# Weighing the values in a gated attention layer: turned probabilities as the stationary operand

## The diff under test

The weighing's operands change places: the turned probabilities (128 by 128 per head) are stationary and 17 columns of values (16 and the column of ones) move. Each result then lies with queries on the partitions, in one 32-column place per head. The copy os, the turns of turn_out and their semaphores go, VectorE reads the result where it lies, and a batch's result is added to X one round after its scores instead of two. Two later uses of PSUM banks 6 and 7 are exchanged.

```diff
@@ -348,9 +345,9 @@
         N_SMALL = 4
         EARLY = NB - 2
         TURNED = (bank[0], bank[3], bank[0], bank[1])
-        ROUTED = (bank[2], bank[6])
+        ROUTED = (bank[2], bank[7])
         BASE = (bank[4], bank[5], bank[0], bank[1])
-        GATES = (bank[3], bank[7])
+        GATES = (bank[3], bank[6])
         FIRST = 2
         N_CLEAR = NE * TE // 8 + -(-NT // 8)
 
@@ -662,8 +659,6 @@
                 pe.wait_ge(xn_done, b + 1)
                 if b > 0:
                     pe.wait_ge(qh_done, b)
-                if b >= 4:
-                    pe.wait_ge(attn_done, b - 3)
                 for c in range(2):
                     last = pe.transpose(TB[:, c * P:(c + 1) * P], xn[b % 2][:, c * P:(c + 1) * P], ident[:, :])
                 last.then_inc(q_turned, 1)
@@ -683,23 +678,13 @@
                 if r == 0:
                     pe.wait_ge(va_done, b + 1)
                     if b > 0:
-                        pe.wait_ge(os_done, b)
+                        pe.wait_ge(out_step, b * 2)
                 pe.wait_ge(pt_done, b * NG + r + 1)
                 for j in range(G):
                     h = 8 * (j // 2) + 2 * r + j % 2
-                    last = pe.matmul(OB[32 * j:32 * j + 32, r * P:(r + 1) * P], va[b % 2][:, h, :], pt[r % 2][:, j, :],
+                    last = pe.matmul(OB[:, h * OH:h * OH + HD + 1], pt[r % 2][:, j, :], va[b % 2][:, h, 0:HD + 1],
                                      start=True, stop=True, skip_group_check=True)
                 last.then_inc(pv_done, 1)
-
-            def turn_out(b):
-
-                pe.wait_ge(os_done, b + 1)
-                pe.wait_ge(qh_done, min(b + 4, NB))
-                if b > 0:
-                    pe.wait_ge(attn_done, b)
-                for k in range(NG):
-                    last = pe.transpose(TB[:, k * P:(k + 1) * P], os_[:, k, :], ident[:, :])
-                last.then_inc(o_turned, 1)
 
             pairs = [0]
 
@@ -722,7 +707,7 @@
                 last.then_inc(h_turned, 1)
 
             turn_query(0)
-            for b in range(NB + 2):
+            for b in range(NB + 1):
                 if b < NB:
                     score(b)
                 if b + 1 < NB:
@@ -730,9 +715,6 @@
                 if 1 <= b <= NB:
                     turn_probs(b - 1, 0)
                     turn_probs(b - 1, 1)
-                if b >= 2:
-                    turn_out(b - 2)
-                if 1 <= b <= NB:
                     weigh_values(b - 1, 0)
                     turn_probs(b - 1, 2)
                     weigh_values(b - 1, 1)
@@ -960,12 +942,6 @@
                 act.activation(pt[r % 2][:, :, :], PTB[r % 2][:, :].rearrange("p (g s) -> p g s", g=G),
                                ACT.Copy).then_inc(pt_done, 1)
 
-            def copy_out(b):
-                act.wait_ge(pv_done, (b + 1) * NG)
-                if b > 0:
-                    act.wait_ge(o_turned, b)
-                act.activation(os_[:, :, :], OB[:, :].rearrange("p (r s) -> p r s", r=NG), ACT.Copy).then_inc(os_done, 1)
-
             def exponent(b, half):
                 act.wait_ge(shifted, 2 * b + half + 1)
                 some = pr[:, half * 8:(half + 1) * 8, :]
@@ -1004,8 +980,6 @@
                     exponent(b, 0)
                 else:
                     copy_pair(TURNED[0], HT[:, 0:2, :, :])
-                if b > 0:
-                    copy_out(b - 1)
                 if b < NB:
                     exponent(b, 1)
                 if b + 2 < NB:
@@ -1135,7 +1109,7 @@
             await_deviations()
 
 
-            TB = bank[7]
+            OB = bank[6]
 
             def query(b):
 
@@ -1163,16 +1137,11 @@
                     ins.then_inc(out_step, 1)
                     dve.wait_ge(out_step, b * 2 + k)
 
-                dve.wait_ge(o_turned, b + 1)
-                o = TB[:, :].rearrange("p (r c o d) -> p c r o d", r=NG, c=2, o=2)
-                then(1, dve.reciprocal(rsum[:, :].rearrange("p (c r o) -> p c r o", c=2, r=NG), o[:, :, :, :, HD]))
-
-                for c in range(2):
-                    ins = dve.tensor_tensor(on[:, c * P:(c + 1) * P].rearrange("p (r o d) -> p r o d", r=NG, d=HD),
-                                            o[:, c, :, :, 0:HD],
-                                            rsum[:, c * 8:c * 8 + 8].rearrange("p (r o) -> p r o", r=NG).unsqueeze(3).broadcast_to([P, NG, 2, HD]),
-                                            ALU.mult)
-                then(2, ins)
+                dve.wait_ge(pv_done, (b + 1) * NG)
+                o = OB[:, :].rearrange("p (h d) -> p h d", d=OH)
+                then(1, dve.reciprocal(rsum[:, :], o[:, :, HD]))
+                then(2, dve.tensor_tensor(on[:, :].rearrange("p (h d) -> p h d", d=HD), o[:, :, 0:HD],
+                                          rsum[:, :].unsqueeze(2).broadcast_to([P, NH, HD]), ALU.mult))
                 dve.scalar_tensor_tensor(out=X[:, b, :], in0=on[:, :], scalar=tg[:, 0:1], in1=X[:, b, :], op0=ALU.mult,
                                          op1=ALU.add).then_inc(attn_done, 1)
 
@@ -1207,14 +1176,13 @@
                     dve.wait_ge(tanh_done, 1)
                 if b < 2:
                     next_statistics(range(4 + 2 * b, 6 + 2 * b))
-                if b >= 2:
-                    add_attention(b - 2)
-            dve.wait_ge(stats_done, EARLY)
-            add_up(range(EARLY))
+                if b >= 1:
+                    add_attention(b - 1)
+                if b == EARLY:
+                    dve.wait_ge(stats_done, EARLY)
+                    add_up(range(EARLY))
             await_deviations()
-            norm(range(0, 2))
-            add_attention(NB - 2)
-            norm(range(2, 4))
+            norm(range(0, 4))
             add_attention(NB - 1)
             dve.wait_ge(stats_done, NB)
             add_up(range(EARLY, NB))
```

More of the change, by code:

```diff
@@ L146, in flamingo_two_layers @@
         mx = sb("mx", [P, NH])
-        os_ = sb("os", [P, NG, P])
         on = sb("on", [P, DM])
@@ L245, in flamingo_two_layers @@
         pv_done = sem("pv_done")
-        os_done = sem("os_done")
-        o_turned = sem("o_turned")
         attn_done = sem("attn_done")
```

## The computation

```python
# x: (8, 128, 256), ctx: (8, 128, 256), everything float32
q, k, v = heads(layernorm(x)), heads(ctx), heads(ctx)    # 16 heads of 16
scores  = einsum('bhqd,bhkd->bhqk', q, k) * 0.25, masked where key > query
p       = exp(scores - max(scores))
out     = einsum('bhqk,bhkd->bhqd', p / sum(p), v)
x       = x + tanh(g_xattn[0]) * out
```

## Baseline

| what | before |
|---|---|
| median of 3 runs | 350.06 us (349.97 to 351.19) |
| profiled execution, its own time | 347.58 us |
| profiled execution, span of the trace | 345.4 us |
| TensorE busy | 306.7 us, 89% of the span |
| VectorE busy | 227.6 us, 66% |
| ScalarE busy | 127.2 us, 37% |
| chain that ended last | PE 62%, DVE 12%, ACT 7%, POOL 6%, issue 5%, DMA 5% |

### Its profile

How to read it: one execution, slowest core, us unless ns; L and a number is a source line. 1 busy time by engine, 2 the same in 40 slices (tenths; PEclk the granted TensorE clock), 3 DMA queues, 4 the chain that set the end, 5 groups by cost and what they waited for, 6 DMA issues and landing times.

```text
span 345.4 us, 7021 instructions
## 1 busy us (share of the span) xinstructions
PE 306.7 (89%) x2003; PEld 238.2 (69%) x2004; DVE 227.6 (66%) x484; ACT 127.2 (37%) x222; POOL 221.4 (64%) x228
## 2 busy tenths in 40 slices
PE   4989889888999959687888999999999999999861
PEld 1455555576878848445357888888888888888751
DVE  4899898888798998956524454455455544554554
ACT  2377787763330021022023434343334434343410
POOL 6699972414667849573604399989799998303662
PEclk9999999999999999995899999999999999999995
DMA  5862299999933000471311335353526260101426
GB/s 159 261 220 92 82 329 343 347 343 341 324 109 146 2 0 0 194 265 46 121 47 31 95 126 182 113 176 119 206 81 228 91 228 30 46 30 32 134 85 194
DMA packets 35445, 51.78 MB, mean 150 GB/s; under 512 B 3328, under 2 KB 29920, under 8 KB 35040
## 3 DMA queue, kind: packets, MB, share of 16 engines
q1 hardware_dynamic: 28832, 28.44, 25.6%
q0 software_dynamic: 6016, 20.98, 17.4%
q10 hardware_dynamic: 576, 2.10, 1.6%
HBM read 33.91 MB, written 17.59 MB: 149 GB/s over the span
## 4 chain that ended last, share of the span: by engine, by line
PE 62%; DVE 12%; ACT 7%; POOL 6%; issue 5%; DMA 5%; SPq 1%; POOLq 1%; DVEq 0%; ACTq 0%
PE pair L893 25%; PE scores L893 9%; PE scores L899 7%; PE pair L678 4%; ACT pr L972 3%; DVE z L1279 2%; POOL sorted_x L561 2%; DMA X<-in_x 2%; POOL gy L605 2%; PE bank L690 2%; DVE pr L1157 1%; PE scores L799 1%; PE pair L799 1%; PE pair L769 1%; PE pair L801 1%
## 5 line engine op out<-in xcount | busy, mean ns | idle before, releaser
L893 PE MATMUL pair<-s2h,h1h 128*128 x92 | 38.1, 414 | 1.4 <-issue 1.4
L545 POOL TENSOR_TENSOR kv<-CT 128x512 f32<-128x512 f32 x32 | 32.8, 1046 | 8.3 <-PE pair L801 5.8
L893 PE MATMUL pair<-s2h,h1l 128*128 x92 | 36.0, 392 | 0.0
L893 PE MATMUL pair<-s2l,h1h 128*128 x92 | 35.9, 390 | 0.0
L1058 ACT ACTIVATE a<-a 128x512 f32<-128x512 f32 x23 | 14.6, 633 | 50.0 <-DVE a L1440 50.0
L1440 DVE TENSOR_TENSOR a<-pair,B 128x512 f32<-128x512 f32 x23 | 15.9, 692 | 23.5 <-PE pair L893 23.5
L1069 ACT ACTIVATE a<-a 128x512 f32<-128x512 f32 x23 | 14.5, 632 | 42.0 <-DVE a L1462 42.0
L993 ACT ACTIVATE HN<-X,mrs,rstd 128x256 f32<-128x256 f32 x20 | 10.5, 589 | 51.8 <-POOL mrs L465 51.8
L893 PE MATMUL pair<-s3h,h2h 128*128 x92 | 26.2, 285 | 2.4 <-DVE h2l L1426 2.4
L501 POOL TENSOR_TENSOR s2l<-raw,s2h 128x2048 fp32r<-128x2048 f32 x6 | 27.7, 4617 | 0.5
L899 PE MATMUL scores<-ident,a 128*128 128x128 f32 x184 | 25.3, 276 | 1.6 <-ACT a L1058 1.1
(11 more groups left out here) (220 smaller groups left out, 833.6 us busy)
## 6 DMA issues: line engine op xcount, KB each, us to landing
raw<-in_w POOLq DMA_DIRECT2D x16, 512.0 KB, 3.9
raw<-in_w POOLq DMA_DIRECT2D x8, 1024.0 KB, 6.0
sorted_x<-zeros SPq DMA_DIRECT2D x8, 1024.0 KB, 10.3
xg<-sorted_x SPq DMA_DIRECT2D x23, 128.0 KB, 2.0
sorted_y<-yt SPq DMA_DIRECT2D x23, 128.0 KB, 1.7
B<-kernels SPq DMA_DIRECT2D x1, 2048.0 KB, 9.6
sorted_y<-zeros SPq DMA_DIRECT2D x2, 1024.0 KB, 10.7
B<-in_b ACTq DMA_DIRECT2D x1, 2048.0 KB, 7.1
```

Of the source, the lines that this page charges most:

```text
L545: pool.tensor_tensor(o, kk.unsqueeze(3).broadcast_to(shape), kk.unsqueeze(2).broadcast_to(shape), ALU.mult).then_inc(kv_done, 1)
L893: last = pe.matmul(o, a[:, j, :], w[:, bass.ds(e % 2, 1), j, :].rearrange("p o n -> p (o n)"), start=(j == 0 and m == 0), stop=(j == n_k - ...
```

## Timing with the edit

The changed kernel takes 366.04 us, the median of four runs (359.9 to 368.84), against 350.01 us (349.14 to 351.19) before. Forecast were 354.3 us, and at most 357.3.

The account below looks back on a forecast made before the run. The prediction took TensorE to bound each attention round, at 7.9 us: 0.7 more in 7 rounds, about +5 us, less about 0.8 in the last, gives +4.2 and 354.3 us, between 350.8 and 357.3.

Parts of the forecast that it names:

- the turns of the result and its copy lie on the path: Attention rounds: the removed turns, 0.44 us, and ScalarE's removed copy, 0.59 us, were said to lie on the chain of waits.
- a weighing that stays cheap: Attention: stationary loads hide, a weighing stays near 0.4 us, 0.9 us a round gained, about 343 us; chance of faster 0.10.
- A weighing at 0.86 us instead of 0.36: Attention: eight passes at 107 ns, priced from the logits, replace 0.36 us; four weighings add 2.0 us to a round.
- TensorE becomes the bound, 7.9 us a round: Attention rounds: TensorE's work rises from 6.47 to 8.0 us and sets the pace; 7.9 us taken against 7.19.
- The last round gives back 0.8 us: End of attention: nothing is copied or turned after the last weighing, which returns about 0.8 us.
- 0.7 more in each of 7 rounds: Attention: the step that adds the longer rounds into about +5 us for the kernel.

## Afterwards

### Why the prediction was wrong

**The main cause.** The kernel became slower for two reasons, both in the attention's weighing. Its passes load 128 stationary columns instead of 32, which makes TensorE the bound of every round; and with only 17 columns moving under each load, TensorE's clock falls to half again and again. With 128 columns moving over the same loads and with the same waits, the clock stayed at 1.00 through the attention, and the kernel took 357.51 us, 2.3% over the kernel before (1.0170 to 1.0282). That is the price of the passes in the new schedule; against the same schedule with the old operands (348.11 us) it is 9.4 us. The changed kernel took 359.9 to 372.8 us in eight runs, so the clock cost by estimate 2 to 15 us beyond that (359.9 - 357.51 and 372.75 - 357.51), though its passes are slightly shorter. The two shortest of the eight lie at the edge of the other kernel's scatter (356.28 to 360.37), the other six above it. The prediction had the first reason and not the second.

**That the turns of the result and its copy lie on the path: right, but their removal was worth about half of what was priced.** They were priced at 0.44 and 0.59 us a round. With the old operands of the weighing kept in the new schedule, and the variances taken as late as before, the kernel took 345.86 us, 1.2% under the kernel before. With the variances early, as the change has them, it took 348.11 us. The prediction's figure for a weighing that stays cheap, about 343 us, was too low by 3 to 5 us: it took 0.9 us a round, but a round fell from 7.19 to 6.70 us only, where maxima, shift and scores follow each other on VectorE and TensorE.

**A weighing at 0.86 us instead of 0.36: right at full clock.** It came from 107 ns a pass in the logits, whose 128 stationary columns meet 8 moving ones. The trace after has 0.80 us for eight passes, and 3.59 for the four weighings of a full-clock round (1.04, 0.80 and 1.75 for the last two) where 3.44 was priced. The Trainium skill (TensorE: Matmul & The Clock Gate, section "Step-by-step: what each phase is for") says that the time of a stationary load scales with its column count. This case's traces agree in direction and not in proportion: a load shows 109 ns with 32 columns and 192 with 128 (medians), and eight passes take 0.36 and 0.80 us, in spite of 17 moving columns instead of 128.

**TensorE becomes the bound, 7.9 us a round: right at full clock, with 8.09 measured.** The attention stage at full clock (length times mean granted clock, an estimate) is 68 us against 62.9 before, 5 us more; the forecast for the whole kernel was 4.2.

**The last round gives back 0.8 us: not seen.** With 128 columns moving, a round took 8.26 us, 1.07 more than before, and the stage was 8.3 us longer (71.14 for 62.86), more than seven such rounds (7.5). VectorE's variances of six batches moved ahead of the last maxima in the same change, 1.5 us on the path, and the prediction passed over that move. In the schedule with the old operands, putting them back brought the time from 348.11 to 345.86 us. In the changed kernel it shortened nothing: the stage at full clock was 68.4 us by the same estimate, so what the move costs there is not shown.

**The step that failed: the sum priced every round at full clock.** "I take 7.9 us a round: 0.7 more in each of 7 rounds" holds only while TensorE runs at 2.4 GHz, as it did through the whole attention before (1.00 in the windows). After the change the traces show 1.2 GHz for stretches of 3 to 14 us, in all about 30 and 34 us of the attention stages of two traces (twice 83.04 x 0.18 and 84.85 x 0.20); in a round with such a stretch the untouched score matmuls took 2.02 us instead of 1.08, and the round 10.46 instead of 8.09. Before one such fall TensorE had been without a pause for 4 us by its records, in weighings and turns. What such stretches added to the stage, 14.9 and 17.0 us in the two traces, stood in the sum at nothing. The range, up to 357.3 us, had no case for it, and the result, 366.04 us, lay above it; with the clock held by 128 moving columns the kernel took 357.51 us.

On the clock the Trainium skill (TensorE: Matmul & The Clock Gate, section "What's actually happening") says that a gate sets TensorE's clock by how busy the engine has been. The Trainium skill's section "HAM oscillation — how this bites in real kernels" on the same page puts falls of the clock down to waits between bursts of work. One run here fits that: with the old operands and the early variances, TensorE was busy 0.56 us in 2 us of waiting, and the mean clock was 0.57 over the next 7 us; with the variances put back the stage kept 1.00. The main falls do not fit it. The changed kernel and the one with 128 moving columns have the same waits (TensorE idle for 3.70 and 4.43 us of the stage), and within the attention only the clock of the one with 17 falls; taking the wait for the variances away from the changed kernel left 367.51 us and a mean clock of 0.933 to 0.942. Here the measurement decides: an engine that is busy with stationary loads and few moving columns lost its clock without pausing in its records (2.00 of 2.00 us busy in two windows in a row before one fall).

**What stays open.** Why the falls start in other rounds from run to run, and so why times scatter over 13 us, was not tested. How many moving columns would be enough was not tried either; there are two points, 17 and 128. Nor was it tried whether 17 moving columns alone make the clock fall or only together with the short waits of each round. That the values written differ in the run with 128 columns was not separated from the number of columns; the arithmetic on the other engines is the same in kind and length.

### What to carry to other kernels

Swapping the operands of a small matmul is paid in stationary columns: price it from a row with the same stationary columns and few moving ones, and compare it with the copy and turns it saves, by the round and by what bounds the round next. Then ask what the new stream does to TensorE's clock: a stretch that was busy mainly loading lost it here, and the loss fell on the matmuls behind it too (score matmuls of 2.02 us instead of 1.08). A time that scatters from run to run while the work is the same is a sign to read the granted clock of the stage before anything else.

### What the runs showed of the hardware

A busy TensorE does not keep its clock by being busy in the records: it showed 2.00 us of 2.00 busy in two windows in a row and then half the clock (0.50). Moving 128 columns instead of 17 in each pass cost 0.09 us for eight passes at full clock (0.89 for 0.80) and made the kernel 8.5 us shorter by the medians, because the clock held. The clock showed 1.00 or 0.50 (2.4 or 1.2 GHz) inside a stretch, and values between only in windows with a change in them.
